# List work ahead of gate work in the capacity experts, the gated delta's decays moved into its pipeline, semaphores cleared by ranges

## The chip, the cores and the metric

One core of one Trainium2 chip. The core has five engines that run their own instruction lists and meet only at semaphores: TensorE (PE, matrix products into PSUM), VectorE (DVE), ScalarE (ACT), GpSimd (POOL) and SyncE (SP, which here only issues DMAs and clears semaphores). The metric is the device time of one execution in microseconds; lower is better.

## The reference, cut to what matters

Two layers, each an attention-like block and a feed-forward block, every one followed by a residual and a layernorm. On 1024 tokens of width 256, with one input chained through:

```python
x = layernorm(x + mamba2(x))            # L0 attention, stage "a"
x = layernorm(x + rerouted_moe(x))      # L0 ffn, 32 experts, stage "b"
x = layernorm(x + gated_delta(x))       # L1 attention, stage "c"
x = layernorm(x + capacity_moe(x))      # L1 ffn, 64 experts, stage "d"

# gated_delta: 32 value heads (two to each of 16 key heads), per time step
g, beta = -exp(A_log) * softplus(a_gate + dt_bias), sigmoid(b_gate)
S = S * exp(g_t);  delta = (v_t - k_t @ S) * beta_t
S = S + outer(k_t, delta);  o_t = q_t @ S

# capacity_moe: top 8 of 64 experts, at most 128 tokens to an expert
xe = zeros(E, 128, 256).at[expert, place].set(x)     # tokens over 128 are dropped
h  = silu(xe @ Wg[e]) * (xe @ Wu[e])                 # 96 wide
y  = sum over a token's 8 choices of weight * (h @ Wd[e])
```

## The kernel before, in words

The eight parts (four blocks, four layernorms) run one after another. Each is a `Stage` with semaphores of its own. Inside a stage there are `nc.Block()`s: each engine gets its list, and at a block's end all engines wait for each other. `Stage.close` (line 92) opens a last block in which SP clears the stage's semaphores with one instruction for each: 61 in stage a, 47 in b, 96 in c, 52 in d and 7 in each of the four layernorms, 284 in all.

**Gated delta (stage c, line 1050)** has two blocks. The first (lines 1107 to 1231, "the head") makes the decays: PE multiplies x by `c_wba` into bank 0 (L1161); DVE and ACT form beta and g (L1198 to L1220); PE makes running sums of g (L1167 to L1172); DVE splits the sums into three bf16 parts (L1222 to L1228), and SP writes these to `c_cum` in DRAM with twelve DMAs of 32 KB (L1141), waits for them, and reads them back as rows of `right` and `left` with twelve small DMAs for each of the heads 0 and 1 (`load_cum`, L1095, L1097). ACT takes the exponentials EB and RE (L1184, L1185), DVE negates EB (L1230). SP has also issued the first weights (`load_front`, `load_out`). After the block's end the second block runs a pipeline over 32 units (16 key heads, two halves of the tokens). Each period interleaves, by the string `ORDER`, a front unit F (projections `q`, convolution `cv` on DVE at L1373, norms), a first solve C (which begins with `mg`, L1410 and L1411, the first reader of `left` and `right`), a second solve D and an output O. The first period has only F of unit 0, the second F of unit 1 and C of unit 0; O first comes in the fourth. DVE begins the second block with two memsets (L1773).

**Capacity experts (stage d, line 1786)**: after the router, `steps` writes one order for all engines out by hand. For e from -3 to 63 each engine does, as far as it takes part, `turned(e+3)`, `gated(e+2)`, `lists(e+10)`, `down(e)`; the lists of the first seven experts come ahead of the loop.

- `lists(e)`: DVE builds a one-hot slot table `d_slot` (L2028); PE multiplies it with `d_tab` (L1924) to get the token numbers and weights of the expert's places. After every fourth expert DVE waits for PE and makes `d_who` and `d_wt` (L2034 to L2039).
- `turned(e)`: PE transposes the gathered rows `d_xe` (L1932), ACT copies them (L1962).
- `gated(e)`: PE makes gate and up products (L1942), ACT the silu (L1967), DVE the product `d_hh` (L2046).
- `down(e)`: PE (L1950), then ACT scales by the weight into `d_ye` (L1974).
- POOL, in an order of its own: `gather(e+6)` (L1883, indirect DMA out of DRAM), then `scatter(e)` (L1889, indirect DMA that adds into one of two sums in DRAM; it waits for `d_ye` and for the scatter of e-2 to land). SP keeps 16 experts of weights ahead.

Of the kernel before, what the change touches and what calls it, by code (L numbers as in the profile page):

```python
# [24 lines left out]
P = 128  # L25
# [56 lines left out]
class Stage:  # L82
# [967 lines left out]
def gated_delta(nc, mem, dram):  # L1050

    with ExitStack() as ctx:
# [36 lines left out]
        def load_cum(sp, j, s, again=True):  # L1089
# [16 lines left out]

        with ExitStack() as ctx2:
            def sb2(n, shape, dt=F32):
                return ctx2.enter_context(nc.sbuf_tensor(f"c_{n}", shape, dt))

            wba, rows = sb2("wba", [P, KT, 2 * C_NV]), sb2("rows", [P, 2, C_NV])
            z1, z2 = sb2("z1", [P, C_NK, NH]), sb2("z2", [P, C_NK, NH])
            zhi, zlo = sb2("zhi", [P, C_NK * NH], BF16), sb2("zlo", [P, C_NK * NH])
            parts, rest = sb2("parts", [P, 3, 512], BF16), sb2("rest", [P, 512])
            got_wba, got_rows, got_nw, got_ind = sem("got_wba"), two("got_rows"), sem("got_nw"), sem("got_ind")
            ba, raw, t1, g_made, dec, dec_copied = (sem(n) for n in ("ba", "raw", "t1", "g_made", "dec", "dec_copied"))
            consts_made, cum_psum, rest_ready, parts_made, cum_out, cleared = (
                sem(n) for n in ("consts_made", "cum_psum", "rest_ready", "parts_made", "cum_out", "cleared"))
            step = Count(sem("step"))
            with nc.Block() as block:  # L1120

                @block.sync
                def _(sp):
                    sp.dma_start(wba[:], dram["c_wba"].rearrange("(k p) n -> p k n", p=P)).then_inc(got_wba, 16)
                    for k, n in enumerate(("c_dt_bias", "c_A_log")):
                        sp.dma_start(rows[:, k, :], dram[n].partition_broadcast(P)).then_inc(got_rows[k], 16)
                    with nc.allow_non_contiguous_dma("one vector"):
                        sp.dma_start(nw[:], dram["c_normw"].rearrange("(p a) -> p a", a=1)).then_inc(got_nw, 16)

                    for j in range(2):  # L1130
                        load_front(sp, j, j, False)
                        load_out(sp, j, j, False)
                    U16 = mybir.dt.uint16
                    for s in range(2):
                        sp.dma_start(right[0:C_ROWS, s, :, :].bitcast(U16),
                                     dram["c_ind"].unsqueeze(1).to_broadcast([C_ROWS, 4, 512])).then_inc(got_ind, 16)
                    sp.wait_ge(parts_made, 3)
                    for k in range(6):
                        ab, part = divmod(k, 3)
                        for f in range(2):  # L1140
# [4 lines left out]
                    for j in range(2):  # L1145
                        load_cum(sp, j, j, False)
# [974 lines left out]
```

## Time and profile before

| what | us |
|---|---|
| median of three runs (lowest, highest) | 2218.41 (2214.07, 2220.31) |
| the profiled execution, its span | 2231.62, 2229.8 |
| first layernorm's statistics (end of stage a) | 241.2 |
| second (end of b) | 521.4 |
| third (end of c) | 1855.1 |
| fourth (end of d) | 2219.1 |

Times of rows are us from the span's start. The four layernorm rows divide the span: a 241, b 280, c 1334 and d 364 us, each with its layernorm's start. A row of the timeline gives start, duration, engine, line, operation, what it writes and reads; in square brackets stands how long its engine sat idle before it and what ended that. PEld is TensorE's weight load, PE its matmuls. A row merges instructions of a line that follow each other (x8).

### The profile page before, as it was taken

The page shows a single profiled execution, that of the slowest core. Times are in us where ns is not written, and L with a number is a line of the kernel's source. Part 1 is how long each engine was busy: PE and PEld are TensorE (multiplying, and loading weights), DVE is VectorE, ACT ScalarE, POOL GpSimd, SP SyncE. Part 2 cuts the span into 40 slices and gives each one's busy share as a digit, 9 for nine tenths or more (in the row PEclk, how much of TensorE's full clock was granted, in tenths as well). Part 3 has the DMA queues.
Part 4 walks back from the last instruction along what each step waited for, and adds up shares of the span by engine and source line. Part 5 has one row for each costly group of instructions (what it writes and reads, how often), then busy time and mean ns, then how long its engine had stood idle before and what let it go on. Part 6 is the DMA issues. An engine that isn't in the chain of part 4 may idle for free. (4 is left out here: it accounts for less than half of the span.)

```text
span 2229.8 us, 66757 instructions
## 1 busy us (share of the span) xinstructions
PE 1911.6 (86%) x27564; PEld 1249.9 (56%) x27564; DVE 1274.3 (57%) x2640; ACT 952.9 (43%) x2582; POOL 678.6 (30%) x553
## 2 busy tenths in 40 slices
PE   7999699995589999999999999999999983566663
PEld 4444444443256667666766667676666663455452
DVE  6556351113477777767767677777677745333332
ACT  4445211101355655656555555656465631122221
POOL 3111014220013232323223232323223230566663
PEclk9999699996789999999999999999999995566656
DMA  6000423101000000000000000000000005355544
GB/s 130 1 1 1 171 63 109 57 1 48 6 13 13 23 12 23 13 14 22 23 14 12 24 13 13 24 23 13 14 23 3 12 2 150 83 116 118 118 87 94
DMA packets 68524, 94.80 MB, mean 43 GB/s; under 512 B 17994, under 2 KB 50746, under 8 KB 68154
## 3 DMA queue, kind: packets, MB, share of 16 engines
q1 hardware_dynamic: 55354, 72.77, 10.9%
q0 software_dynamic: 12288, 16.79, 4.6%
q8 instruction: 232, 3.80, 0.7%
q14 instruction: 90, 0.74, 0.1%
q10 hardware_dynamic: 560, 0.71, 0.1%
HBM read 76.34 MB, written 13.89 MB: 40 GB/s over the span
## 5 line engine op out<-in xcount | busy, mean ns | idle before, releaser
L1373 DVE SCALAR_TENSOR_TENSOR c_cv<-bank,c_cw,c_cv 128x510 f32<-128x510 f32 (+2 forms) x384 | 284.7, 742 | 27.0 <-ACT c_cv L1326 22.4
L1298 PE MATMUL bank<-XT,c_wq 128*128 128x512 f32 x512 | 257.0, 637 | 43.1 <-DVE c_cv L1373 25.0
L1700 POOL TENSOR_TENSOR R<-R,c_rp 128x512 f32<-128x512 f32 x64 | 81.4, 1273 | 459.0 <-ACT c_rp L1669 459.0
L1298 PEld LDWEIGHTS bank<-XT,c_wq 128*128 128x128 f32 x512 | 95.0, 201 | 135.5 <-issue 103.5
L806 PE MATMUL bank<-XT,b_wgu 128*128 128x512 f32 x384 | 169.8, 600 | 0.0
L1326 ACT ACTIVATE c_cv<-bank,c_cw 128x512 f32<-128x512 f32 x128 | 87.5, 683 | 183.0 <-PE bank L1298 182.8
L1690 POOL TENSOR_TENSOR c_ors<-c_om,c_pows 128x8 f32<-128x8 f32 x32 | 52.5, 1640 | 304.9 <-DVE c_om L1675 304.9
L2046 DVE TENSOR_TENSOR d_hh<-d_sg,bank 96x128 f32<-96x128 f32 x64 | 18.1, 283 | 195.6 <-ACT d_sg L1967 195.6
L1889 POOL DMA_INDIRECT sum<-d_ye,d_who x64 | 101.4, 1585 | 82.2 <-ACT d_ye L1974 78.2
L1642 PE MATMUL bank<-c_wo,c_gt 128*128 128x256 f32 x512 | 125.5, 389 | 1.0 <-DVE c_gt L1683 1.0
L806 PEld LDWEIGHTS bank<-XT,b_wgu 128*128 128x128 f32 x384 | 73.8, 193 | 91.5 <-issue 91.5
L915 DVE TENSOR_TENSOR b_hh<-b_sg,bank 128x512 f32<-128x512 f32 x48 | 33.0, 687 | 160.0 <-PE bank L806 152.3
L1924 PE MATMUL bank<-d_tab,d_slot 128*128 128x6 bf16 x512 | 23.6, 169 | 114.8 <-DVE d_slot L2028 114.8
L1628 PE MATMUL bank<-XT,c_wz 128*128 128x512 f32 x256 | 120.9, 616 | 0.0
L1883 POOL DMA_INDIRECT d_xe<-x,d_who x64 | 104.3, 1630 | 49.2 <-DVEq L2041 30.0
L1424 PEld LDWEIGHTS bank<-c_inv,c_up 32*32 32x32 f32 x8192 | 82.8, 105 | 58.9 <-issue 55.1
L795 POOL TENSOR_TENSOR b_hh<-b_hh,b_cwb 128x512 f32<-128x512 f32 x48 | 59.9, 1263 | 174.4 <-DVE b_hh L915 101.5
L1441 PEld LDWEIGHTS bank<-c_tb,c_nb 32*32 32x32 f32 x8192 | 83.7, 106 | 46.9 <-issue 46.6
L1441 PE MATMUL bank<-c_tb,c_nb 32*32 32x32 f32 x8192 | 99.1, 195 | 9.3 <-issue 6.1
L1642 PEld LDWEIGHTS bank<-c_wo,c_gt 128*128 128x128 f32 x512 | 96.5, 193 | 15.2 <-issue 1.4
L662 DVE TENSOR_TENSOR a_wt<-bank,a_gt 128x512 f32<-128x512 f32 x128 | 84.6, 687 | 33.7 <-ACT bank L502 33.2
L873 ACT ACTIVATE b_sg<-bank 128x512 f32<-128x512 f32 x48 | 28.7, 597 | 174.9 <-PE bank L806 174.9
(341 smaller groups left out, 4312.3 us busy)
## 6 DMA issues: line engine op xcount, KB each, us to landing
d_wgu<-in_d_wgu SPq DMA_DIRECT2D x64, 192.0 KB, 2.4
c_wq<-in_c_wq SPq DMA_DIRECT2D x16, 512.0 KB, 3.6
b_wgu<-in_b_wgu SPq DMA_DIRECT2D x8, 768.0 KB, 9.1
b_cwb<-cw_t SPq DMA_DIRECT2D x32, 192.0 KB, 3.1
d_wd<-in_d_wd SPq DMA_DIRECT2D x64, 96.0 KB, 2.4
b_cwb<-cw_t SPq DMA_DIRECT2D x32, 128.0 KB, 3.0
c_wz<-in_c_wz SPq DMA_DIRECT2D x16, 256.0 KB, 2.7
c_wo<-in_c_wo SPq DMA_DIRECT2D x16, 256.0 KB, 3.0
```

Of the source, the lines that this page charges most:

```text
L662: nc.vector.tensor_tensor(wt[:, at % A_RING, :, :], four(bank[at % A_RING][:]), gt[:, i, :].unsqueeze(1).to_broadcast([P, 4, P]), ALU.mult ...
L806: last = nc.tensor.matmul(bank[2 * (n % 2) + part][:], wgu[:, g, k, part, b, :], mem.XT[:, k, tokens(h)], start=k == 0, stop=k == KT - 1)
L1298: last = nc.tensor.matmul(b[:], wq[:, s, k, ct * P:(ct + 1) * P], mem.XT[:, k, p * 512:p * 512 + 512], start=k == 0, stop=k == KT - 1)
L1326: nc.scalar.activation(cv[:, ct, :], b[:], ACT.Copy, scale=cw[:, s, ct, C_TAPS - 1:C_TAPS]).then_inc(tap0, 1)
L1373: nc.vector.scalar_tensor_tensor(out=acc[:, :, back:], in0=src[:, :, 0:SEQ - back], scalar=cw[:, s, ct, w:w + 1], in1=acc[:, :, back:], op ...
L1424: last = nc.tensor.matmul(A[x, bcol(q)], up[x, p, q, x], inv[x, p, q, :], start=True, stop=True)
L1441: last = nc.tensor.matmul(B[x, bcol(q)], nb[x, p, q, :], tb[x, p, q, :], start=True, stop=True)
L1628: last = nc.tensor.matmul(b[:], wz[:, s, k, tile(r)], mem.XT[:, k, p * 512:p * 512 + 512], start=k == 0, stop=k == KT - 1)
L1642: last = nc.tensor.matmul(b[:, q * 256:(q + 1) * 256], gt_[:, r, tile(a)], wo[:, s, r, :], start=r == 0, stop=r == C_R - 1)
L1700: nc.gpsimd.tensor_tensor(r, r, rp[:, n, :], ALU.add).then_inc(added, 1)
L1883: pool.indirect_dma_start(out=xe[:, e % X_RING, :], out_offset=None, in_=x_dram[:, :], in_offset=bass.IndirectOffsetOnAxis(ap=who[:, e:e + ...
L1889: pool.indirect_dma_start(out=sums[e % 2][:, :], out_offset=bass.IndirectOffsetOnAxis(ap=who[:, e:e + 1], axis=0), in_=ye[:, e % Y_RING, : ...
```

## The change

Three edits. In `Stage.close` SP clears each run of neighbouring semaphore numbers with one instruction that takes a range. In the capacity experts the order inside a step is `turned, lists, gated, down`, on every engine. In gated delta the first block is gone: its instructions stand at the front of the pipeline's block. SP's come first in SP's list, in their old order. PE makes the `c_wba` product (now into bank 4) first, then the pipeline's `q0` and `q1` of unit 0, then the running sums (`between`, called after step `("q", 1)` of the first period; banks 5 to 7), then goes on with `q2`. ACT does its share likewise: exponentials and logarithm first, EB and RE after the first two taps. DVE does its two memsets, then all of its share of the decays, then the pipeline. POOL's memsets come ahead of its pipeline. The temporaries lie in tiles of the output step (`on`, `gt2`, `zz`, `rp`). `c_cum` changes layout from `(j, k, n, t)` to `(j, n, k, t)`: four writes of 96 KB replace twelve, and each row of `right` is read as sixteen pieces of 256 bytes instead of one of 4 KB.

```diff
+    def runs(self):
+        out = []
+        for n in sorted(s.num for s in self.sems):
+            if out and out[-1][1] == n:
+                out[-1][1] = n + 1
+            else:
+                out.append([n, n + 1])
+        return out
...
-                for s in self.sems:
-                    sp.sem_clear(s)
+                for first, end in self.runs():
+                    sp.sem_clear(range(first, end))
...
-                src = dram["c_cum"][j, k]
-                sp.dma_start(right[5 * k:5 * k + 1, s, :, :].rearrange("p g n -> p (g n)"),
-                             src.rearrange("n t -> (n t)").unsqueeze(0)).then_inc(got_cum[s], 16)
+                src = dram["c_cum"][j, :, k, :]
+                sp.dma_start(right[5 * k:5 * k + 1, s, :, :].rearrange("p g (q t) -> p (g q) t", q=4),
+                             src.unsqueeze(0)).then_inc(got_cum[s], 16)
...
+        wba = on[:, 0, :].rearrange("p (k n) -> p k n", k=KT)
+        rows = on[:, 1, 0:2 * C_NV].rearrange("p (k n) -> p k n", k=2)
...
-        def period(eng, front, solve, out, F=None, C=None, D=None, O=None):
+        def period(eng, front, solve, out, F=None, C=None, D=None, O=None, between=None):
...
+                if between and (kind, st_) == ("F", ("q", 1)):
+                    between(eng)
...
-            go(F=fixed(0))
+            go(F=fixed(0), between=between)
...
             @block.sync
             def _(sp):
+                sp.dma_start(wba, dram["c_wba"].rearrange("(k p) n -> p k n", p=P)).then_inc(got_wba, 16)
...
+                for j in range(2):
+                    load_front(sp, j, j, False)
+                    load_out(sp, j, j, False)
...
+                sp.wait_ge(parts_made, 3)
+                by_kind = dram["c_cum"].rearrange("j n k t -> (j n) k t")
+                for ab in range(2):
+                    for f in range(2):
+                        sp.dma_start(by_kind[f * P:(f + 1) * P, 3 * ab:3 * ab + 3, :],
+                                     parts[:, :, ab * 256 + f * P:ab * 256 + f * P + P]).then_inc(cum_out, 16)
+                sp.wait_ge(cum_out, 16 * 4)
+                sp.wait_ge(got_ind, 16 * 2)
+                sp.wait_ge(cleared, 1)
+                for j in range(2):
+                    load_cum(sp, j, j, False)
+                sp.wait_ge(got_nw, 16)
                 load_front(sp, 2, 0)
...
             @block.tensor
             def _(pe):
-                program(pe, pe_front, pe_solve, pe_out)
+                pe_raw(pe)
+                program(pe, pe_front, pe_solve, pe_out, pe_sums)
...
             @block.scalar
             def _(act):
-                program(act, act_front, act_solve, act_out)
+                act_raw(act)
+                program(act, act_front, act_solve, act_out, act_decays)
...
-                for part, ahead in ((turned, TURNED), (gated, GATED), (lists, LISTS), (down, 0)):
+                for part, ahead in ((turned, TURNED), (lists, LISTS), (gated, GATED), (down, 0)):
...
-                 "cw_t": ((B_E, TOK), F32), "c_cum": ((C_NK, 6, TILES * C_R, P), BF16)}
+                 "cw_t": ((B_E, TOK), F32), "c_cum": ((C_NK, TILES * C_R, 6, P), BF16)}
```

## Rows read from the trace of the kernel before

**Rows 1.** The waits: engine, line, waited for; us in total, times, longest.
```profile
PE bank L1924 <- DVE d_slot L2028: 114.8, 63, 7.0
```

**Rows 2.** The timeline, one step of stage d at half clock.
```profile
1992.62 1.21 DVE L2028 TENSOR_TENSOR d_slot<-d_iotab,d_placeb 128x1024 bf16<-128x1024 bf16 x1
...
1993.89 0.38 PE L1924 MATMUL bank<-d_tab,d_slot 128*128 128x6 bf16 x8 [1.82 <-DVE d_slot L2028]
...
1994.13 1.20 PE L1950 MATMUL bank<-d_wd,d_hh 96*128 96x256 f32 x2
...
1995.55 1.91 PE L1942 MATMUL bank<-d_xet,d_wgu 128*96 128x128 f32 x8
...
1998.01 1.21 DVE L2028 TENSOR_TENSOR d_slot<-d_iotab,d_placeb 128x1024 bf16<-128x1024 bf16 x1
1998.01 2.08 POOL L1883 DMA_INDIRECT d_xe<-x,d_who  x1 [0.30 <-issue]
```

**Rows 3.** The timeline, one step of stage d at full clock.
```profile
2004.67 0.35 PE L1924 MATMUL bank<-d_tab,d_slot 128*128 128x6 bf16 x8 [1.82 <-DVE d_slot L2028]
...
2005.62 1.04 PE L1942 MATMUL bank<-d_xet,d_wgu 128*96 128x128 f32 x8
...
2008.47 0.36 PE L1924 MATMUL bank<-d_tab,d_slot 128*128 128x6 bf16 x8 [1.82 <-DVE d_slot L2028]
```

**Rows 4.** The timeline, the products of experts 0 and 55 on DVE.
```profile
1905.95 0.28 DVE L2046 TENSOR_TENSOR d_hh<-d_sg,bank 96x128 f32<-96x128 f32 x1 [4.85 <-ACT d_sg L1967]
...
2171.60 0.28 DVE L2046 TENSOR_TENSOR d_hh<-d_sg,bank 96x128 f32<-96x128 f32 x1 [3.97 <-ACT d_sg L1967]
```

**Rows 5.** The timeline, POOL after the last slot table.
```profile
2178.61 1.59 POOL L1889 DMA_INDIRECT sum<-d_ye,d_who  x1 [0.30 <-issue]
...
2180.51 0.99 POOL L1883 DMA_INDIRECT d_xe<-x,d_who  x1 [0.30 <-issue]
...
2181.80 1.59 POOL L1889 DMA_INDIRECT sum<-d_ye,d_who  x1 [0.30 <-issue]
```

**Rows 6.** Windows: length, busy us (instructions) of PE, PEld, DVE, ACT, POOL; clock; DMA.
```profile
572.80:583.00 10.20, 6.53 (x17) 2.37 (x15) 8.24 (x12) 6.74 (x15) 0.00 (x0) 1.00 0.00 0
...
1962.00:1979.00 17.00, 11.34 (x64) 9.10 (x62) 4.26 (x6) 3.49 (x11) 11.72 (x7) 0.50 0.53 122
1979.00:1985.90 6.90, 3.47 (x37) 3.06 (x38) 3.54 (x8) 1.67 (x6) 4.74 (x4) 0.99 0.55 100
```

**Rows 7.** The timeline, the head of stage c and its first period.
```profile
540.73 0.19 DVE L1198 COPY c_parall<-bank 128x32 f32<-128x32 f32 x1 [6.54 <-PE bank L1161]
...
547.90 0.29 PE L1167 MATMUL bank<-c_inclb,c_zhi 128*128 128x128 bf16 x1 [7.21 <-DVE c_zlo L1220]
...
551.92 0.29 DVE L1230 TENSOR_SCALAR c_parall<-c_parall 128x256 f32<-128x256 f32 x1
552.03 7.88 SPq L1141 DMA_DIRECT2D c_cum<-c_parts  x12
...
569.24 5.47 PE L1298 MATMUL bank<-XT,c_wq 128*128 128x512 f32 x8 [18.16 <-PEq L1120]
...
573.90 4.53 DVE L1373 SCALAR_TENSOR_TENSOR c_cv<-bank,c_cw,c_cv 128x510 f32<-128x510 f32 x6 [1.13 <-ACT c_cv L1326]
...
588.62 0.38 PE L1410 MATMUL bank<-c_blocked,identb 128*128 128x512 bf16 x1
```

**Rows 8.** The timeline, the last and first work on either side of two stage ends.
```profile
530.05 0.58 ACT L160 COPY XT<-bank 128x512 f32<-128x512 f32 x1 [0.27 <-PE bank L171]
531.69 0.40 SPq L1124 DMA_DIRECT2D c_wba<-in_c_wba  x1
...
1847.97 1.26 POOL L1700 TENSOR_TENSOR R<-R,c_rp 128x512 f32<-128x512 f32 x1 [1.06 <-ACT c_rp L1669]
...
1855.06 2.71 DVE L139 BATCH_NORM_STATS2 ln_c_stats<-R 128x6 f32<-128x256 f32 x8 [14.12 <-PEq L93]
```

**Rows 9.** The scatter's line by itself: from issue to landing.
```profile
DMA to landing us min/median/max: 3.7/3.8/4.1
```

More of the change, by code:

```diff
@@ L1755, in _, with pe_raw, pe_sums @@
                 load_out(sp, C_NK - 1, 1)
+            def pe_raw(pe):
+                pe.wait_ge(got_wba, 16)
+                for i in range(TILES):
+                    for k in range(KT):
+                        last = nc.tensor.matmul(bank[4][:, i * 64:(i + 1) * 64], mem.XT[:, k, i * P:(i + 1) * P], wba[:, k, :],
+                                                start=k == 0, stop=k == KT - 1)
+                last.then_inc(ba, 1)
+            def pe_sums(pe):
+                pe.wait_ge(g_made, 2)
+                for f in range(2):
+                    half = slice(f * P, (f + 1) * P)
+                    nc.tensor.matmul(bank[7][:, f * P:(f + 1) * P], zhi[:, half], inclb[:], start=True, stop=True)
+                    last = nc.tensor.matmul(bank[7][:, 256 + f * P:256 + (f + 1) * P], zlo[:, half], mem.incl, start=True, stop=True)
+                last.then_inc(cum_psum, 1)
+                flat = z1.rearrange("p j n -> p (j n)")
+                nc.tensor.matmul(bank[5][:, 0:256], mem.incl, flat, start=True, stop=True)
+                nc.tensor.matmul(bank[6][:, 0:256], mem.later, flat, start=True, stop=True).then_inc(dec, 1)
@@ L1763, in _, with act_raw @@
                 program(pool, pool_front, pool_solve, pool_out)
+            def act_raw(act):
+                act.wait_ge(raw, 1)
+                act.wait_ge(got_rows[1], 16)
+                nc.scalar.activation(rows[:, 1, :], rows[:, 1, :], ACT.Exp)
+                nc.scalar.activation(z2, z2, ACT.Exp)
+                nc.scalar.activation(parall[:, :, BETA, :], parall[:, :, BETA, :], ACT.Exp, scale=-1.0).then_inc(t1, 1)
+                act.wait_ge(t1, 1)
+                nc.scalar.activation(z2, z2, ACT.Ln, bias=1.0).then_inc(t1, 1)
@@ L1774, in _ @@
                 dve.wait_ge(padded, 2)
+                nc.vector.tensor_copy(mem.R[:], mem.X[:])
+                nc.vector.tensor_copy(inclb[:], mem.incl)
+                nc.vector.tensor_scalar(blocked[:], mem.later.unsqueeze(1).to_broadcast([P, 4, P]), C_BLOCKED, None, ALU.mult)
+                dve.wait_ge(ba, 1)
+                dve.wait_ge(got_rows[0], 16)
+                view = bank[4][:].rearrange("p (i j c) -> p i j c", i=TILES, c=2 * C_R)
+                for i in range(TILES):
+                    step.inc(nc.vector.tensor_copy(parall[:, :, BETA, i * C_R:(i + 1) * C_R], view[:, i, :, 0:C_R]))
+                    step.inc(nc.vector.tensor_tensor(z1[:, :, i * C_R:(i + 1) * C_R], view[:, i, :, C_R:],
+                                                     rows[:, 0, :].rearrange("p (j r) -> p j r", r=C_R), ALU.add))
@@ new lines, in _ @@
+                step.wait(dve)
+                for i in range(TILES):
+                    v = z1[:, :, i * C_R:(i + 1) * C_R]
+                    step.inc(nc.vector.scalar_tensor_tensor(out=v, in0=v, scalar=-1.0,
+                                                            in1=rows[:, 1, :].rearrange("p (j r) -> p j r", r=C_R),
+                                                            op0=ALU.mult, op1=ALU.mult))
+                step.wait(dve)
+                flat = z1.rearrange("p j n -> p (j n)")
@@ L1775, in _ @@
+                nc.vector.tensor_copy(parts[:, 1, :], rest).then_inc(parts_made, 1)
+                dve.wait_ge(parts_made, 2)
+                nc.vector.tensor_tensor(parts[:, 2, :], rest, parts[:, 1, :], ALU.subtract).then_inc(parts_made, 1)
+                dve.wait_ge(dec_copied, 1)
+                step.inc(nc.vector.tensor_scalar(parall[:, :, NEB, :], parall[:, :, EB, :], -1.0, None, ALU.mult))
+                step.wait(dve)
                 program(dve, dve_front, dve_solve, dve_out)
```

159 lines of the change are left out of this document (42 added, 117 removed).

## The prediction, made before the changed kernel was seen

> **What bounds the kernel now.** I read the stage ends in the timeline first: only stages c and d and the stage ends are touched. Then, for d, the waits, one step of the timeline at each clock level, and the windows; for c, the timeline from the head to the first `mg`.
>
> In stage d the waits show TensorE idle 114.8 us for slot tables [rows 1]. A step shows why. DVE starts a slot table at 1992.62; PE's list products follow (1993.89), then `down` (1994.13), `turned`, `gated` (1995.55 to 1997.46); silu and the DVE product follow, and only then does DVE start the next table (1998.01) [rows 2]. So the order makes one ring of all the work of a step: 1998.01 - 1992.62 = 5.39 us at 1.2 GHz, and 2008.47 - 2004.67 = 3.80 us at 2.4 GHz [rows 3]. From the product of expert 0 to that of expert 55 the mean is (2171.60 - 1905.95)/55 = 4.83 us [rows 4], a mixture of both levels. No engine is full: in 17.0 us at half clock PE is busy 11.34 and POOL 11.72 [rows 6].
>
> At the head of stage c all engines wait for SP: the decays are done on DVE at 551.92 + 0.29 = 552.21, but the pipeline starts on PE at 569.24, after 18.16 us of idleness that ends with the block, and DVE's first convolution at 573.90 [rows 7]. In between SP issues twelve writes in 7.88 us and then reads.
>
> **The change part by part.**
>
> *Lists ahead of gates.* The new ring is table, list products, gated, silu, product, next table; `down` and `turned` leave it, since PE does them while DVE builds the next table. From list products to gated PE took 1995.55 - 1993.89 = 1.66 us at half clock, of which the list products hold 1994.13 - 1993.89 = 0.24 [rows 2], so 1.42 us leave: 5.39 - 1.42 = 3.97. At full clock 2005.62 - 2004.67 = 0.95 [rows 3]; less at most 0.24, 0.71 leave: 3.80 - 0.71 = 3.09. The cover is the 1.82 us that PE waits from gated's end to a finished table [rows 2, 3]; it is longer than 1.42, so nothing of `down` or `turned` stays on the ring. Queued behind the new wait for a table on PE are gated and `down`; the table was started right after the previous product, so the wait is the ring itself. On DVE the product now stands behind a table and, in each fourth step, behind the making of `d_who`, which waits for the list products; PE needs 1.04 us or more for gated in that time, which covers most of it. I cost that at nothing; uncovered it would be under 1 us in 14 steps, 14 us.
>
> What is late next is POOL. It has one gather and one scatter to a step. Once the tables end, it runs at its own pace, 2181.80 - 2178.61 = 3.19 us a step [rows 5], more than the 3.09. And a gather that starts while a table is built takes 2.08 us [rows 2] where it takes 0.99 without one [rows 5]: it seems to stand until the table ends. That would make POOL's step up to 3.19 + 1.09 = 4.28. A table is built once a step and covers some third of it, so I expect part of that in part of the steps.
>
> The Trainium skill ("SBUF — State Buffer", "SBUF: two separate sides") says that a VectorE instruction with two SBUF inputs and a GpSimd instruction that reads SBUF exclude each other, whichever starts first. By that rule the trace agrees in the one direction, with the 2.08 us gather [rows 2]; the other direction is rival 3.
>
> *Clock.* At full clock a step of d keeps PE busy 3.47/6.9 = 50%, and the level fell after 6.9 us; at half clock 67% for 17.0 us until it rose [rows 6]. In the new ring the same work (0.67 x 5.39 = 3.6 us) fills 91% of 3.97 at half clock, and (0.50 x 3.80 = 1.9 us) 60% of 3.19 at full clock. In the first period of c, with PE busy 6.53/10.2 = 64%, full clock stood through all of the 10.2 us [rows 6]. So I take half of the steps at each level: (3.97 + 3.19)/2 = 3.58 us. Over 55 steps: 55 x (4.83 - 3.58) = **69 us** less. Bounds: all at 4.28, 30 us; all at 3.19, 90 us. The start (first gathers) and the tail of ten steps without tables keep their pace.
>
> *Decays in the pipeline.* PE's list now has q0 and q1 between the `c_wba` product and the sums. Its gap there is 7.21 us (540.69 to 547.90) and q0 and q1 took 5.47 [rows 7], begun at half clock; they fit. ACT's two taps fall into the wait for the sums. DVE's memsets fall into the 6.54 us before 540.73 [rows 7]. SP's DMAs keep their order and times; its waits for the writes now stand ahead of `load_front(2)`, needed four periods later. POOL's memsets come long before its first use. So DVE ends the decays at 552.21 as before, makes `par` (about 0.2) and starts the convolution at 552.4 instead of 573.90: 21.5 us earlier. What is late next is `mg` of unit 0, which reads `left` and `right`: 588.62 - 21.5 = 567.1. With four writes instead of twelve the issue takes between 7.88 x 4/12 = 2.6 us and 7.88 (the bytes are the same); in the longer case the reads of head 0 are issued by 564.5 as now, and have 2.6 us to land. Either way I take no stall; its bound is 2 us. The read of sixteen pieces for one affects 96 small DMAs that are issued periods ahead. PE's clock is less sure, since q2 starts after a pause; a period at half clock would cost some 4 us. I take 1: **20.5 us** less, bounds 15 and 21.5.
>
> *Range clears.* From the last work of stage c to the next stage's first: 1855.06 - 1849.23 = 5.83 us with 96 semaphores; for a layernorm with 7, 531.69 - 530.63 = 1.06 [rows 8]. That is 4.77/89 = 0.054 us a semaphore, on the path, since all engines wait. 284 semaphores cost 15.2 us. One clear of a range is not in the trace; if it costs what one clear costs, and a stage needs one or two, 14.6 us are saved; if it walks through its semaphores, nothing. A slower instruction than now, above 15.2/8 = 1.9 us, would be a loss; no row has a semaphore instruction near that. I take **13 us**, by the nearest row.
>
> **Sum.** 69 + 20.5 + 13 = 102.5 us. The profiled execution took 2231.6 us; it would take 2129.1. The median of the runs shown, 2218.41, lies 13.2 below it; on that scale the forecast is 2218.4 - 102.5 = **2116 us**.
>
> **The rivals.**
>
> 1. *Half clock throughout d.* For: it holds 17.0 of 23.9 us now [rows 6]. Against: PE gets busier. 55 x (4.83 - 3.97) = 47; with the rest (20.5 + 13 = 33.5), 80.5: 2138 us.
> 2. *POOL stands behind every table.* For: the 2.08 us gather [rows 2]. Against: the gather shifts in the step as soon as POOL is the bound, and can fall beside the table. 30 + 33.5 = 63.5: 2155 us.
> 3. *A table stands behind a running gather.* The table then starts late by up to a gather's 0.99 us [rows 5], and that is on the ring: 3.09 + 0.99 = 4.08 a step at full clock. Against: the tables that meet POOL's work now take 1.21 us like any other [rows 2]. 55 x (4.83 - 4.08) = 41; with the rest, 74.5: 2144 us. This is the rule of the Trainium skill's page "SBUF — State Buffer" in its other direction.
> 4. *Full clock throughout, POOL at its floor.* For: 60% busy, near the 64% of c's first period [rows 6]. Against: full clock has lasted 6.9 us at a time here. 90 + 33.5 = 123.5: 2095 us. The Trainium skill ("TensorE: Matmul & The Clock Gate", Part 1) says that the engine is slow by default and activity releases it; the busier ring would then have more of the full level, and the sum by that is this rival's.
> 5. *A range clear costs what it replaces.* 2129 us, inside the forecast's own range.
> 6. *Slower: the scatters' landing becomes the ring.* A scatter waits for that of e-2 to land, now 3.8 us after issue [rows 9]. With shorter steps the same bytes come in less time: the DMA engines' share, 0.53 [rows 6], becomes 0.53 x 4.83/3.58 = 0.72. If landing grew past 2 x 4.83 = 9.7 us, d would be slower than now; past 2 x (4.83 + 33.5/55) = 10.9 us the whole kernel. At 11.5 us a step is 5.75: +51 - 33.5 = +17, 2235 us. Against: landings vary only from 3.7 to 4.1 [rows 9].
> 7. *The reorder doesn't do what it says:* tables still come late through some wait that I overlooked. Then 33.5 us remain: 2185 us.
>
> **How the numbers follow.** Forecast 0.50 (2103 to 2131); rivals 1 to 7: 0.12, 0.12, 0.04, 0.13, 0.05, 0.02, 0.02. The likeliest gives 2116. With 6 and 7 left out, and the outer halves of 2 and 4, the range is 2094 to 2156. A measurement here tells 0.3% (7 us) from no change. All cases but 6 are faster by far more than that: faster 0.97, within 0.3% 0.01, slower 0.02.
>
> **What would show it.** Right: PE's list products start right after `turned`; a step of 3.97 us wherever the clock is 1.2 GHz; POOL's waits for `d_ye` shrink, and gathers of 2.08 us become fewer than now. The convolution of unit 0 starts some 21 us sooner relative to the stage's start, and no PE wait ahead of `mg`. The gap after stage c falls from 5.83 to about 1.1 us. Wrong: scatters longer than 1.59 us [rows 5] or tables longer than 1.21 [rows 2], PE waiting for `d_xe` in every step (POOL bound above 3.6), PE waiting for `c_cum` reads, or gaps at stage ends that stay.

## The result and the profile after

The changed kernel took 2129.41 us (median; 2119.48 to 2168.36) beside 2219.36 for the kernel before: ratio 0.957, 95% interval 0.951 to 0.962. Measured again it took 2121.74 us beside 2228.51: ratio 0.955 (0.950 to 0.961). The forecast was 2116, and its range of 2094 to 2156 held the time.

In the first profiled execution stage a, which the change touches only at its end, stood at half clock for longer (granted clock 0.50 from 100 to 180 us, with TensorE busy for 76.56 of these 80 us) and took 43 us more than before; so all rows of "after" below come from a second execution of the same kernel, with a span of 2115.0 us (before 2229.8). Stage d took 286.8 us in the first and 285.6 in the second. Lines of stage c and d in it are other lines than before: the list products are L1928, the slot table L2032, the product L2050, the scatter L1893, the gather L1887, the convolution L1268.

From one layernorm's first statistic to the next (the first from the start of the span):

| stage | before, us | after, us | difference |
|---|---|---|---|
| a | 241.22 | 236.68 | -4.5 |
| b | 280.21 | 276.22 | -4.0 |
| c | 1333.63 | 1305.99 | -27.6 |
| d | 364.04 | 285.60 | -78.4 |

**Stage d.** The waits of the whole kernel after (engine, line, waited for; us in total, times, longest). TensorE's wait for slot tables fell from 114.8 us [rows 1] to 51.1; its wait for gathered rows (`d_xe`) rose from 8.6 to 33.6.

```profile
PE bank L1928 <- DVE d_slot L2032: 51.1, 46, 7.0
...
PE bank L1936 <- DMA d_xe<-x,d_who: 33.6, 25, 2.9
```

The products of expert 0 and expert 55, as in [rows 4]: (2059.79 - 1869.79)/55 = 3.45 us a step, where 4.83 stood.

```profile
1869.79 0.28 DVE L2050 TENSOR_TENSOR d_hh<-d_sg,bank 96x128 f32<-96x128 f32 x1 [3.46 <-ACT d_sg L1971]
...
2059.79 0.28 DVE L2050 TENSOR_TENSOR d_hh<-d_sg,bank 96x128 f32<-96x128 f32 x1 [0.48 <-ACT d_sg L1971]
```

The timeline of a step at half clock (compare [rows 2]). Product to product it takes 1881.94 - 1877.89 = 4.05 us, where table to table took 5.39; TensorE's wait for the table fell from 1.82 to 0.54 us, since `down` and `turned` now stand in that time.

```profile
1877.89 0.28 DVE L2050 TENSOR_TENSOR d_hh<-d_sg,bank 96x128 f32<-96x128 f32 x1 [2.63 <-ACT d_sg L1971]
1878.10 1.22 DVE L2032 TENSOR_TENSOR d_slot<-d_iotab,d_placeb 128x1024 bf16<-128x1024 bf16 x1
...
1879.37 0.37 PE L1928 MATMUL bank<-d_tab,d_slot 128*128 128x6 bf16 x8 [0.54 <-DVE d_slot L2032]
...
1881.94 0.28 DVE L2050 TENSOR_TENSOR d_hh<-d_sg,bank 96x128 f32<-96x128 f32 x1 [1.39 <-ACT d_sg L1971]
```

The timeline of a step at full clock (compare [rows 3]). There are two paces in it: the ring, table to table, takes 1897.78 - 1894.65 = 3.13 us; POOL, scatter to scatter, 1897.22 - 1894.03 = 3.19.

```profile
1894.03 1.59 POOL L1893 DMA_INDIRECT sum<-d_ye,d_who  x1 [0.30 <-issue]
...
1894.65 1.22 DVE L2032 TENSOR_TENSOR d_slot<-d_iotab,d_placeb 128x1024 bf16<-128x1024 bf16 x1
...
1897.22 1.59 POOL L1893 DMA_INDIRECT sum<-d_ye,d_who  x1 [0.30 <-issue]
...
1897.78 1.22 DVE L2032 TENSOR_TENSOR d_slot<-d_iotab,d_placeb 128x1024 bf16<-128x1024 bf16 x1
```

Each step the scatter slides 0.06 us towards the table. Six steps later it still starts 0.25 us ahead of one and takes its 1.59; at the seventh it starts 0.14 us ahead and takes 2.82, and the next gather 2.22, each 1.2 us longer than alone. Neither ends with the table: the scatter ends 1919.21 - 1917.74 = 1.47 us after it, the gather 1921.73 - 1920.86 = 0.87, so both did nearly all of their work once the table was done. Soon after that TensorE waits for rows (last two lines).

```profile
1913.16 1.59 POOL L1893 DMA_INDIRECT sum<-d_ye,d_who  x1 [0.30 <-issue]
...
1913.41 1.22 DVE L2032 TENSOR_TENSOR d_slot<-d_iotab,d_placeb 128x1024 bf16<-128x1024 bf16 x1
...
1916.39 2.82 POOL L1893 DMA_INDIRECT sum<-d_ye,d_who  x1 [0.34 <-issue]
1916.53 1.21 DVE L2032 TENSOR_TENSOR d_slot<-d_iotab,d_placeb 128x1024 bf16<-128x1024 bf16 x1
...
1919.51 2.22 POOL L1887 DMA_INDIRECT d_xe<-x,d_who  x1 [0.30 <-issue]
1919.65 1.21 DVE L2032 TENSOR_TENSOR d_slot<-d_iotab,d_placeb 128x1024 bf16<-128x1024 bf16 x1
...
1923.84 0.44 PE L1936 MATMUL bank<-masks,d_xe 128*128 128x128 f32 x2 [1.18 <-DMA d_xe<-x,d_who]
...
1928.79 0.69 PE L1936 MATMUL bank<-masks,d_xe 128*128 128x128 f32 x2 [2.94 <-DMA d_xe<-x,d_who]
```

The windows (columns as in [rows 6]) of three stretches: from product 0 to product 55; the 13.6 us from within the last of these waits on, at half clock; and the 47.8 us after them, at full clock.

```profile
1869.79:2059.79 190.00, 129.53 (x1098) 103.18 (x1098) 88.02 (x166) 57.35 (x163) 148.32 (x103) 0.86 0.67 147
...
1927.80:1941.40 13.60, 11.05 (x62) 8.94 (x62) 4.97 (x10) 3.58 (x10) 11.16 (x9) 0.50 0.67 135
1941.40:1989.20 47.80, 29.46 (x298) 23.97 (x298) 24.13 (x46) 15.07 (x44) 39.27 (x29) 1.00 0.77 174
```

A mean clock of 0.86 between levels 1.00 and 0.50 means that half clock held (1 - 0.86)/0.5 = 28% of the 190 us, some 53 us or 13 steps of 4.05. The same stretch of before has a mean of 0.63 (74% at half clock).

**Stage c.** The timeline of its head (compare [rows 7]). The first convolution starts 542.93 - 522.86 = 20.07 us after the stage's first DMA, where it was 573.90 - 531.69 = 42.21 ([rows 7, 8]); the first `mg` follows at 558.74, 35.88 after the start, where it was 56.93, and the product that reads the `c_cum` rows comes right behind it without a wait.

```profile
522.86 0.40 SPq L1642 DMA_DIRECT2D c_on<-in_c_wba  x1
...
531.70 5.36 PE L1193 MATMUL bank<-XT,c_wq 128*128 128x512 f32 x8
...
539.10 0.23 PE L1691 MATMUL bank<-c_inclb,c_zz 128*128 128x128 bf16 x1 [2.04 <-DVE c_gt L1767]
...
542.61 2.04 SPq L1659 DMA_DIRECT2D c_cum<-c_rp  x4
...
542.93 4.52 DVE L1268 SCALAR_TENSOR_TENSOR c_cv<-bank,c_cw,c_cv 128x510 f32<-128x510 f32 x6
...
549.72 4.53 DVE L1268 SCALAR_TENSOR_TENSOR c_cv<-bank,c_cw,c_cv 128x510 f32<-128x510 f32 x6 [2.27 <-ACT c_cv L1221]
...
558.74 0.38 PE L1305 MATMUL bank<-c_blocked,identb 128*128 128x512 bf16 x1
559.05 0.39 PE L1306 MATMUL bank<-c_right,c_left 30*128 30x512 bf16 x1
```

**Stage ends.** After stage c, from the end of POOL's last work to the first statistic: 1818.89 - (1816.75 + 1.26) = 0.88 us, where it was 5.83 [rows 8]. In stages a, b and d DVE writes last, and its idle time ahead of the statistics fell from 4.85, 3.45 and 3.61 us to 0.96, 0.90 and 0.99.

```profile
1816.75 1.26 POOL L1595 TENSOR_TENSOR R<-R,c_rp 128x512 f32<-128x512 f32 x1 [1.31 <-ACT c_rp L1564]
...
1818.89 1.41 DVE L149 BATCH_NORM_STATS2 ln_c_stats<-R 128x6 f32<-128x256 f32 x4 [9.42 <-PEq L103]
```

### The profile page after: what moved, and what is told of

Same layout as the page of the kernel before. It is cut to its first block and busy times, and to the rows that moved or that the text cites. A ratio compares the mean times of both kernels' runs of the same rounds, so it can differ in the third digit from the quotient of the medians.

```text
span 2166.6 us, 66403 instructions
## 1 busy us (share of the span) xinstructions
PE 1904.6 (88%) x27504; PEld 1227.8 (57%) x27564; DVE 1274.1 (59%) x2640; ACT 955.1 (44%) x2582; POOL 653.2 (30%) x553
## 5 line engine op out<-in xcount | busy, mean ns | idle before, releaser
L1268 DVE SCALAR_TENSOR_TENSOR c_cv<-bank,c_cw,c_cv 128x510 f32<-128x510 f32 (+2 forms) x384 | 284.6, 742 | 28.0 <-ACT c_cv L1221 23.5
L512 ACT ACTIVATE bank<-bank 128x512 f32<-128x512 f32 x128 | 73.1, 582 | 94.3 <-PE bank L382 94.3
L1893 POOL DMA_INDIRECT sum<-d_ye,d_who x64 | 104.8, 1637 | 32.8 <-issue 16.2
L1465 DVE TENSOR_TENSOR c_nb<-bank,masks 128x256 f32<-128x256 f32 x128 | 54.4, 425 | 75.3 <-PE bank L1319 73.5
L1319 PE MATMUL bank<-c_inv,c_up 32*32 32x32 f32 x8192 | 97.7, 195 | 1.0 <-issue 0.7
```

The costliest lines, as they stand in the source:

```text
L512: nc.scalar.activation(bank[at % A_RING][:], bank[at % A_RING][:], ACT.Exp).then_inc(e_ready, 1)
L1268: nc.vector.scalar_tensor_tensor(out=acc[:, :, back:], in0=src[:, :, 0:SEQ - back], scalar=cw[:, s, ct, w:w + 1], in1=acc[:, :, back:], op ...
L1319: last = nc.tensor.matmul(A[x, bcol(q)], up[x, p, q, x], inv[x, p, q, :], start=True, stop=True)
L1893: pool.indirect_dma_start(out=sums[e % 2][:, :], out_offset=bass.IndirectOffsetOnAxis(ap=who[:, e:e + 1], axis=0), in_=ye[:, e % Y_RING, : ...
```

## The experiments

**The same kernel again.**

> The changed kernel once more, unchanged, for a trace in which the untouched stages a and b run as in the kernel before. My forecast's terms, each from the same points as in the prediction: stage d from its first layernorm statistic to the end about 69 us shorter, unit 0's first convolution about 20.7 us after the start of stage c instead of 42.2, the gap after stage c about 1.1 us instead of 5.83; whole kernel 0.950 to 0.962 of the kernel before. In d a step of 3.97 us at half clock and of 3.19 us (POOL's pace) at full clock. If POOL stands behind each table (rival 2) a step is 4.28 us; if the clock is full throughout (rival 4) the mean step is near 3.19 us.

Its rows are those above. Stage d was 78.4 us shorter where 69 were expected. The two paces were as forecast to within 2%: 4.05 us for 3.97, 3.19 for 3.19. The clock lay between rival 4 and the forecast, and POOL's stands (rival 2) were rare: 14 of 64 gathers took over 1.35 us, where 39 did before.

**The order alone.**

On the kernel before:

```diff
-for part, ahead in ((turned, TURNED), (gated, GATED), (lists, LISTS), (down, 0)):
+for part, ahead in ((turned, TURNED), (lists, LISTS), (gated, GATED), (down, 0)):
```

> The kernel before with the lists ahead of the gates alone. If the gain in d belongs to the order (my theory) this run is 69 us faster (0.969; by the changed kernel's first trace, where stage d came out 77 us shorter with 4 us of that from the clears, 73 us or 0.967). Rival: d is faster in the changed kernel because of what ran ahead of it (an earlier, busier stage c leaves another clock); then this run gains less than 50 us, and its d shows half clock for more of its steps. PE's list products start right after the transposes, and DVE's d_hh wait for ACT falls from 195.6 us in total to about 120.

2167.81 us, ratio 0.972 (0.966 to 0.978): 62 us less. Its stage d took 295.52 us in the trace (364.04 before) with 3.53 us a step, and the windows show a mean clock of 0.83 there (0.63 before, 0.86 in the changed kernel); DVE's wait for the silu fell from 195.6 to 126.2 us. The stages ahead of d were still the old ones, so the gain is the order's: stage d lost 68.5 us, and the rival (less than 50) falls, though the interval over all runs (49 to 75) just touches it. This stage d is 9.9 us longer than that of the changed kernel, of which the clear at its end is 2.6; what makes up the rest is not shown.

**The decays alone.**

The gated delta of the changed kernel (its edit of the diff above, with the layout of `c_cum`), and the rest of the kernel before. Its core, for TensorE:

```diff
+                pe_raw(pe)
-                program(pe, pe_front, pe_solve, pe_out)
+                program(pe, pe_front, pe_solve, pe_out, pe_sums)
```

> The kernel before with the decays inside the gated delta's block (and the new layout of c_cum) alone. Theory: 20.5 us (15 to 21.5) faster, 0.991; the first convolution of unit 0 is 20 to 22 us earlier counted from the stage's first DMA, and the reads of c_cum stay hidden. Rival: the reads of c_cum, which cost SP about 0.5 us each in the changed kernel's first trace instead of about 0.3 (24 of them, 13.2 us instead of 7.5), end after unit 0's mg wants them and take 1 to 6 us of the gain back: then PE waits for SP ahead of mg and the gain is 15 to 19 us.

2209.31 us, ratio 0.992 (0.989 to 0.996): 18 us less. Stage c took 1312.44 us for 1333.63, 21.2 less. The first convolution stands 588.50 - 568.50 = 20.00 us after the first DMA:

```profile
568.50 0.40 SPq L1632 DMA_DIRECT2D c_on<-in_c_wba  x1
...
588.50 4.52 DVE L1258 SCALAR_TENSOR_TENSOR c_cv<-bank,c_cw,c_cv 128x510 f32<-128x510 f32 x6
```

The first `mg` starts at 604.47, 35.97 us after that DMA, and the product that reads the `c_cum` rows follows at 604.78 without a wait, so the slower reads of `c_cum` were not waited for: by the trace the rival falls. The time of the whole kernel (10 to 25 us less) does not tell the two apart.

**The range clears alone.**

On the kernel before:

```diff
-                for s in self.sems:
-                    sp.sem_clear(s)
+                for first, end in self.runs():
+                    sp.sem_clear(range(first, end))
```

> The kernel before with semaphores cleared by ranges alone. Theory: 13 us (0 to 14.6) faster, 0.994; the gap after stage c falls from 5.83 to about 0.9 us, after stage b from 3.45 to about 0.9, and each layernorm's stage end loses about 0.3 us. Rival: one range clear walks through its semaphores at 0.054 us each: no gain, gaps as before. Second rival: part of the gaps hid other work (transfers of the next stage that now start earlier but don't land earlier): gaps fall, the time by less than 9 us.

2209.75 us, ratio 0.991 (0.988 to 0.995): 12 to 28 us less. The gap after stage c in its trace is 0.87 us. Both rivals fall: a range costs about what one clear does. The three parts alone give 61.9 + 17.6 + 19.8 = 99.3 us; together they gave 0.0447 x 2228.5 = 99.6. They add up, with intervals of 8 to 13 us to either side of each part.

**What sets a step's pace.** The next two leave out work, to move one pace at a time. From here on all edits are on the changed kernel. Here the tables' upper half is zeroed once, ahead of the loop:

```diff
-nc.vector.tensor_tensor(slot[:, e % S_RING, :, :], iotab[:].unsqueeze(1).to_broadcast([P, TILES, D_CAP]),
-                        placeb[:, :, e:e + 1].to_broadcast([P, TILES, D_CAP]), ALU.is_equal)
+nc.vector.tensor_tensor(slot[:, e % S_RING, 0:4, :], iotab[:].unsqueeze(1).to_broadcast([P, 4, D_CAP]),
+                        placeb[:, 0:4, e:e + 1].to_broadcast([P, 4, D_CAP]), ALU.is_equal)
```

> The changed kernel with slot tables of the first four of eight token tiles only (the other four are zero, so tokens 512 to 1023 go to no expert): DVE's table takes about 0.62 us instead of 1.21. Theory: at half clock the ring table, list products, gated, silu, product sets the pace (4.05 us measured) and falls by 0.6 to about 3.45; at full clock POOL sets it (3.19) and nothing falls below 3.19. Mean step from 3.45 to about 3.25. Rival: the ring sets the pace at full clock too (3.13 us there): then steps at full clock fall to about 2.5 and the mean to about 2.8.

The table took 0.68 us, a step at half clock 1869.83 - 1866.31 = 3.52 us (0.53 less for a table 0.53 shorter), and the mean step 3.28. TensorE now waited 49.1 us for gathered rows between products 0 and 55, where it had waited 22.4. So the ring sets the pace at half clock and POOL at full clock, as in the theory.

```profile
1866.31 0.28 DVE L2051 TENSOR_TENSOR d_hh<-d_sg,bank 96x128 f32<-96x128 f32 x1 [2.63 <-ACT d_sg L1971]
1866.51 0.68 DVE L2033 TENSOR_TENSOR d_slot<-d_iotab,d_placeb 128x512 bf16<-128x512 bf16 x1
...
1869.83 0.28 DVE L2051 TENSOR_TENSOR d_hh<-d_sg,bank 96x128 f32<-96x128 f32 x1 [2.63 <-ACT d_sg L1971]
```

The scatter of half the rows:

```diff
-out_offset=bass.IndirectOffsetOnAxis(ap=who[:, e:e + 1], axis=0), in_=ye[:, e % Y_RING, :],
+out_offset=bass.IndirectOffsetOnAxis(ap=who[0:64, e:e + 1], axis=0), in_=ye[0:64, e % Y_RING, :],
```

> The changed kernel with scatters of the first 64 of each expert's 128 rows only (the other rows are added nowhere): POOL's scatter falls from 1.59 us to between 0.8 and 1.3. Theory: at full clock POOL (3.19) and the ring (3.13) nearly tie, so a step there falls only to 3.13, at half clock it stays 4.05, and the mean step falls by less than 0.15 from 3.45. Rival: POOL alone sets the pace at full clock; then steps there fall by the whole of what the scatter loses, to 2.4 to 2.9 us.

A miss that told the most. Where no table is built the scatter lost only 0.16 us (1.43 for 1.59), yet the mean step fell by 0.29, from 3.45 to 3.16, where the theory allowed 0.15 and the rival only what the scatter loses. The timeline and the windows say why: POOL's own work is now 1.43 + 0.99 + 2 x 0.30 = 3.02 us (the two lines from 2049.32 on), less than the ring's 3.13. In the loop it follows the ring (1900.75 - 1897.61 = 3.14): nearly every scatter starts some 0.2 us before a table's end and takes 1.52 to 1.55 us, 0.1 more than alone. Nothing drifts, and the clock's mean is 0.97.

```profile
1897.61 1.55 POOL L1893 DMA_INDIRECT sum<-d_ye,d_who  x1 [0.30 <-issue]
...
1900.75 1.54 POOL L1893 DMA_INDIRECT sum<-d_ye,d_who  x1 [0.30 <-issue]
...
2049.32 0.99 POOL L1887 DMA_INDIRECT d_xe<-x,d_who  x1 [0.30 <-issue]
2050.61 1.43 POOL L1893 DMA_INDIRECT sum<-d_ye,d_who  x1 [0.30 <-issue]
...
1869.57:2043.33 173.76, 109.93 (x1098) 91.09 (x1098) 87.91 (x167) 54.74 (x163) 133.05 (x107) 0.97 0.60 143
```

This run also halves the bytes of the scatters (they landed in 3.2 us for 4.1), so it does not show the drift alone. The runs that follow were made for that.

**POOL's queue, the clock and the ring.** Fewer waits in POOL's gathers:

```diff
-pool.wait_ge(who_ready, e // D_GROUP + 1)
-until(pool, xt_psum, e - X_RING + 1)
+if e % D_GROUP == 0:
+    pool.wait_ge(who_ready, e // D_GROUP + 1)
```

> The changed kernel without the waits of POOL that an earlier wait already covers (the lists' counter at three gathers of four, the transposes' counter at all): same work, shorter queue. Theory: POOL's 0.30 us between two indirect DMAs holds the waits of the second; without them its step falls from 3.19 to 3.05 to 3.15 us, below or near the ring's 3.13, the drift ends or reverses, half clock goes, and the mean step is 3.15 to 3.25 instead of 3.45: stage d 11 to 17 us shorter than the 285.60 of after_again, ratio 0.945 to 0.950. Rival: the 0.30 us belong to the DMA instruction itself: POOL stays at 3.19, stage d stays within 4 us.

The rival was right: the 0.30 us ahead of each indirect DMA stayed, POOL kept 3.19 us, stage d took 286.76, the ratio was 0.953 (0.949 to 0.957).

```profile
1895.78 1.59 POOL L1893 DMA_INDIRECT sum<-d_ye,d_who  x1 [0.30 <-issue]
1897.68 0.99 POOL L1887 DMA_INDIRECT d_xe<-x,d_who  x1 [0.30 <-issue]
```

Extra products on TensorE, 48 after the places and four ahead of each expert's list products:

```diff
+nc.tensor.matmul(bank[b][:, 256:512], onesb[:], chosen[:, 0:4, :], start=True, stop=True)
```

> The changed kernel with extra work on TensorE whose results nobody reads: 48 products of 128x256 bf16 after the places, and four ahead of each expert's list products, where TensorE waits for the slot table anyway (1.39 us at half clock, 1.16 at full clock). Theory: half clock in d comes from pauses of TensorE; the extra work keeps it at full clock, so no step takes 4.05 us; POOL still falls behind the ring of 3.13 and PE still waits for d_xe, so the mean step is POOL's 3.19 plus some collisions, 3.2 to 3.3 instead of 3.45; with a head some 3 us shorter stage d is 11 to 17 us below the 285.60 of after_again. Rival: the level falls for another reason than pauses; then half clock stays, and stage d takes 285 us or up to 20 more.

Mean step 3.35 us, stage d 282.08, ratio 0.953 (0.947 to 0.958); the mean clock between the products rose from 0.86 to 0.95. Stage d is 3.5 us shorter, where 11 to 17 were expected. (The 1.39 us in the expectation is the wait of the first steps, which have no `down` yet; in whole steps at half clock it is 0.54.) So the level rose with TensorE's work, though TensorE's waits for rows fell too, from 22.4 to 13.5 us, and the run does not part the two. This much more of full clock is worth only 55 x (3.45 - 3.35) = 6 us: POOL still slid into the tables (a scatter of 2.78 us with a gather of 2.22 behind it, three times), and 3.35 is not 3.19.

A memset on DVE ahead of each table:

```diff
+nc.vector.memset(low[:, e % TILES:e % TILES + 1], 0.0)
```

> The changed kernel with one more small instruction on DVE in the ring (a memset of one column ahead of each slot table, about 0.06 to 0.1 us). In after_again the ring ran at 3.13 us a step at full clock and POOL at 3.19; in half_scatter, where POOL had 3.12, PE never waited for rows after the head and the clock never fell. Theory (two paces that drift): each step POOL falls 0.06 us further behind, until a scatter and the next gather both start inside a slot table and lose 1.2 us each; PE then waits for d_xe, the clock falls, and steps of 4.05 us follow. A ring of 3.2 us or a little more doesn't outrun POOL: no scatter of 2.8 us, no PE wait for d_xe after the head, no half clock there, mean step 3.2 to 3.25 instead of 3.45, stage d some 12 us shorter than in after_again (285.60) although an engine does more. Rival (POOL's work alone sets the pace, and half clock comes for another reason): the mean step stays 3.45 or grows by up to 0.1, stage d 285 to 291 us.

Inconclusive: the edit did not do what it was for. The memset ran beside the table (it starts 0.02 us after it), the ring kept 3.14 us, the drift stayed, and the mean step was 3.60. Stage d took 294.69 us, 9.1 more than in after_again, with a ratio of 0.954 (0.947 to 0.960); whether the memset or the place of the collisions cost that is not shown.

```profile
1889.06 1.22 DVE L2033 TENSOR_TENSOR d_slot<-d_iotab,d_placeb 128x1024 bf16<-128x1024 bf16 x1
1889.08 0.06 DVE L2032 MEMSET d_low<- 128x1 f32 x1
```

Tables from eight short instructions, with the places as a scalar column:

```diff
-nc.vector.tensor_tensor(slot[:, e % S_RING, :, :], iotab[:].unsqueeze(1).to_broadcast([P, TILES, D_CAP]),
-                        placeb[:, :, e:e + 1].to_broadcast([P, TILES, D_CAP]), ALU.is_equal)
+for i in range(TILES):
+    last = nc.vector.tensor_scalar(slot[:, e % S_RING, i, :], iotab[:], rest[:, i, e:e + 1], None, ALU.is_equal)
```

> The changed kernel with each slot table made by eight short instructions with one tensor input and a column of places as scalar (0.1 to 0.15 us each, 0.8 to 1.2 in all) instead of one of 1.21 us with two inputs; the values are the same. Theory: POOL's indirect DMAs stood behind the long two-input table, so with the short ones no gather stands over 0.2 us and none takes 1.5 us or more; POOL keeps 3.19 us a step at full clock, the ring is at or below it, half clock becomes rare, and the mean step is 3.2 to 3.3 instead of 3.45: stage d 8 to 14 us below the 285.60 of after_again. Rival: the short instructions block POOL in the same way as long as any is left, or POOL blocks them (the Trainium skill, SBUF — State Buffer, SBUF: two separate sides, has either one shut out by the other): gathers of 2 us stay, or the table stretches to 1.8 us and more where a DMA is being issued, and stage d takes 285 to 310 us.

Stage d 277.84 us, 7.8 less than after_again; mean step 3.33, mean clock 0.97, ratio 0.955 (0.950 to 0.960), which the whole kernel's spread does not tell from the changed kernel's. The table came out longer (1.39 us), so the ring took 1907.57 - 1904.27 = 3.30 us, more than POOL's 3.19; and POOL stood less (no gather above 1.5 us, and no wait of TensorE for rows between products 0 and 55). Either could be the reason, so one more run took them apart.

```profile
1904.27 1.39 DVE L2033 TENSOR_SCALAR d_slot<-d_iotab,d_rest 128x128 bf16<-128x128 bf16 x8
...
1907.57 1.39 DVE L2033 TENSOR_SCALAR d_slot<-d_iotab,d_rest 128x128 bf16<-128x128 bf16 x8
```

A wait of DVE for its own product, ahead of each table:

```diff
 until(dve, lists_done, e - S_RING + 1)
+until(dve, h_ready, e - 8)
```

> The changed kernel with one added wait: each slot table of DVE waits until DVE's own product of the step (h_ready) has ended; no work is added. Now the table starts 0.21 us after the product's start, with the wait some 0.33 after it, so the ring of 3.13 us at full clock becomes some 3.25, just over POOL's 3.19. Theory (two paces that drift): POOL no longer falls behind, so no scatter of 2.5 to 2.8 us in a row with a gather of 2.2, TensorE doesn't wait for d_xe after the head, half clock ends with the head, and the mean step is 3.25 to 3.32 instead of 3.45: stage d 7 to 11 us below the 285.60 of after_again, as in one_input, whose table of 1.38 us made a ring of 3.30 (277.84). Rival: what helped one_input was that its short instructions let POOL through; then with the long table POOL's stands remain, half clock comes as in after_again, and each step takes 0.1 us more: stage d 286 to 293 us.

The added wait made it faster: stage d 278.74 us, 6.9 less, mean step 3.37. The table starts 0.39 us after the product (0.21 without the wait), the ring takes 1900.80 - 1897.48 = 3.32 us, and POOL, which could do 3.19, follows it step for step: its scatter starts 0.26 us before the table's end and takes 1.72 us, 0.13 more than alone, and 62 of 64 gathers take 1.0 or less. From 1887.80 us, some four steps after product 0, to product 55 the clock is 1.00 (last line).

```profile
1897.48 1.23 DVE L2033 TENSOR_TENSOR d_slot<-d_iotab,d_placeb 128x1024 bf16<-128x1024 bf16 x1
...
1898.45 1.72 POOL L1893 DMA_INDIRECT sum<-d_ye,d_who  x1 [0.30 <-issue]
...
1900.80 1.23 DVE L2033 TENSOR_TENSOR d_slot<-d_iotab,d_placeb 128x1024 bf16<-128x1024 bf16 x1
...
1887.80:2056.49 168.69, 100.00 (x1021) 82.74 (x1020) 85.57 (x154) 51.45 (x153) 137.34 (x101) 1.00 0.75 160
```

2108.25 us, ratio 0.948 (0.943 to 0.954), the lowest median and ratio of all that compute the whole. Its interval overlaps that of the changed kernel (0.950 to 0.961), so the 7 us rest on stage d's trace. The four traces whose loop keeps both paces (the two of the changed kernel, fewer_waits, old_cum) have a stage d of 285.6 to 286.8 us, and the 278.74 of this one trace lies clear of them; order_only, with the same loop behind the old stages, took longer still. The long table is unchanged here, so one_input's short instructions were not needed; a ring a little slower than POOL was enough.

**The layout of `c_cum`.**

`c_cum` as (heads, 6, rows, tokens) again: one piece to a read into `right` instead of sixteen, twelve writes instead of four.

```diff
-src = dram["c_cum"][j, :, k, :]
+src = dram["c_cum"][j, k]
```

> The changed kernel with the layout of c_cum of before: twelve writes instead of four, and reads of one piece instead of sixteen into the rows of right. Theory: the writes take SP about 6 us longer, the 24 reads about 5.7 us less (7.5 instead of 13.2 us), so the last read of head 0 lands within 2 us of where it does in after_again, the first convolution of unit 0 stays 20 us after the stage's first DMA, and stage c keeps its 1306 us within 3. Rival: the layout is what makes the pipelined start possible: with the old one head 0's reads land 5 us later and unit 0's mg waits for them, 3 to 6 us.

Stage c took 1303.72 us for 1305.99. The twelve writes took SP 7.90 us (four: 2.04), the 24 reads 560.07 + 0.26 - 553.13 = 7.2 (new layout: 13.2), and the `mg` product that reads them stands 560.36 - 524.25 = 36.1 us after the first DMA, without a wait (after_again: 559.05 - 522.86 = 36.2). The layout moves SP's time about; the 2.3 us of stage c lie within what the traces with the new layout show (1302.76 to 1309.24).

```profile
524.25 0.40 SPq L1642 DMA_DIRECT2D c_on<-in_c_wba  x1
...
543.91 7.90 SPq L1659 DMA_DIRECT2D c_cum<-c_rp  x12
...
553.13 0.25 SPq L1105 DMA_DIRECT2D c_right<-c_cum  x1
...
560.07 0.26 SPq L1107 DMA_DIRECT2D c_left<-c_cum  x1
560.36 0.39 PE L1306 MATMUL bank<-c_right,c_left 30*128 30x512 bf16 x1
```

## Why the prediction was right

*Lists ahead of gates, 69 us; measured 55 x (4.83 - 3.45) = 76 in the trace, 62 (49 to 75) alone.* The ring without `down` and `turned` was sized well: 4.05 for 3.97 and 3.13 for 3.09. POOL's floor of 3.19 was exact. TensorE still waits 0.54 us for the table at half clock, where the prediction's own numbers leave 1.82 - 1.42 = 0.40 and its signs none. The mis-sized term is the clock: I took half of the steps at each level, some 13 of 55 were at half clock. With 13 steps of 4.05 the other 42 took (190 - 53)/42 = 3.26 us, POOL's 3.19 and its stands. With the right share the prediction's own paces would have given (13 x 3.97 + 42 x 3.19)/55 = 3.37 us a step and 80 us; the longer steps took 4 of these back. The prediction argued half clock from the ring's busy share. The runs point to TensorE's waits for gathered rows instead: each of the four falls between products 0 and 55 stands beside such a wait, and in held_ring, half_scatter and one_input, where there are none from product 0 to product 55, it stayed full after the first four steps, at a busy share near 60% (100.00/168.69 in held_ring). That the waits make the level fall is not shown. Most of the 17 waits have no fall beside them, and short_table had more of them (36, 49.1 us) at a higher mean clock (0.91). Nor need they be all that moves the level: stage a, which has no such wait, had half clock for 80 us in one trace.

The Trainium skill ("TensorE: Matmul & The Clock Gate", "HAM oscillation — how this bites in real kernels") describes a loop in which waits for DMA make the clock fall again and again. The waits of 1.18 and 2.94 us at the fall to half clock near 1927.8 agree with it as far as they stand together; no run here shows the loop itself.

*Rivals.* 2 and 3 were decided by the collision rows: POOL does stand until a table ends, with the scatter too, but the table takes 1.21 us whichever starts first (the scatters of 1.59 and 2.82 us began 0.25 and 0.14 us ahead of tables of 1.22 and 1.21), so 3 did not come. The scatter of 2.82 us is one of the signs that the prediction itself named as wrong: four of 64 scatters took over 1.8 us, and none of its terms holds a scatter that stands. The Trainium skill's page "SBUF — State Buffer" ("SBUF: two separate sides") gives the pair of ports to whichever starts first of a GpSimd instruction that reads SBUF and a VectorE one with two SBUF inputs, and shuts out the other; by the start times of these rows VectorE was not held up by either, so in that direction the runs do not agree with the page. 4 was half right: the mean clock came out 0.86, but at full clock POOL stood above its floor. 6: landings rose from 3.8 us to a median of 4.1 with a longest of 5.8, far from 9.7. What the prediction did not have is that POOL and the ring, 0.06 us apart, drift through each other.

*Decays, 20.5 us; measured 22.1 at the convolution, 21.1 at `mg`, 21.2 in stage c alone.* The cover was as read: `q0` and `q1` took 5.36 us and ended 2.04 ahead of the sums. The 1 us between convolution and `mg` is lost at the second pair: its convolution waits 2.27 us (549.72) where it waited 0.58 before (the row below). TensorE's `q2` starts after a pause, and the granted clock from 543 to 550 us is 0.76. So the 1 us that the prediction took for TensorE's clock fits, though its 4 us for a whole period at half clock came from no row. "Their times" for SP's DMAs was wrong, since each read of `c_cum` costs SP 0.5 us instead of 0.26, but nothing waited. (Before, head 0's reads were issued by 565.07 us, not by 564.5.)

```profile
579.00 4.53 DVE L1373 SCALAR_TENSOR_TENSOR c_cv<-bank,c_cw,c_cv 128x510 f32<-128x510 f32 x6 [0.58 <-ACT c_cv L1326]
```

*Range clears, 13 us; measured 3.89 + 2.55 + 4.95 + 2.62 = 14.0 at the four large stages and 0.3 at the ends of three of the layernorms.* At the end of the first layernorm the gap stayed (1.07 us before, 1.05 after); why is not known. The gap after stage c ended at 0.88 us, below the 1.06 that I took from a layernorm, since that too held seven clears. In all that is some 15 us, so the upper bound of 14.6 was nearer than the value I took.

*Sum.* 102.5 us were forecast. The runs of the second comparison give 100 (0.0447 x 2228.5); the two profiled executions differ by 2229.8 - 2115.0 = 114.8, of which d and c hold 106.0, a and b, where only the stage ends changed, 8.5. The forecast was made for the profile's d, and the profiled execution of before lay above the median. Alone, the parts gave 61.9, 17.6 and 19.8 us for 69, 20.5 and 13: each forecast lies within its part's interval, and that their sum comes so near is in part luck, since the differences offset each other.

## What to carry over

When two engines of a loop have paces within a few per cent, look at how their instructions lie against each other over many steps: a drift of 0.06 us a step ended in stands of 1.2 us, in waits of TensorE and in half clock, and a small wait in the faster one held them in step and paid for itself. Work that stands between a producer and the only one who waits for it belongs elsewhere: `down` and `turned` stood between the list products and the gates, and now run while DVE builds the next table.

## What was not expected of the hardware

- An indirect DMA on POOL costs nearly the same for half the rows: 1.43 us for 64 rows, 1.59 for 128, each with no table beside it. The 0.30 us ahead of a gather stayed where three of four gathers had no wait left.
- A scatter that began 0.14 us before a table stood until the table's end and ended 1.47 us after it (2.82 us in all), one that began 0.25 us before did not stand (1.59), and neither delayed the table.
- In the new layout of `c_cum` each 4 KB read cost SP 0.5 us of issue, in the old one 0.26. The number of pieces alone does not explain it: a read into `left` moves sixteen pieces of 256 bytes in both layouts, and took 0.26 us in the old one (560.07 in old_cum) and 0.48 in the new.
- A clear of a range of semaphores costs about what one semaphore's clear costs: the gap after stage c (96 semaphores) was 0.88 us, that between a layernorm and stage c (seven) 0.76.
